# An audio tower on eight cores: new step orders, banks and load order, and two broadcast bias steps in place of four

**Profile.** One profiled execution on the slowest core, in us unless ns is written; L12 is line 12 of the kernel. 1 busy time (PEld: TensorE's weight loads), 2 busy tenths in 40 slices (PEclk: granted clock), 3 DMA queues, 4 the chain that ended last, 5 costly groups with the idle time before them and its releaser, 6 DMA issues.

```text
span 144.3 us, 2981 instructions; the slowest of 8 cores (142.8 to 144.3 us)
## 1 busy us (share of the span) xinstructions
PE 134.9 (93%) x862; PEld 113.2 (78%) x862; DVE 129.5 (90%) x342; ACT 107.5 (75%) x197; POOL 104.1 (72%) x180
## 2 busy tenths in 40 slices
...
GB/s 109 255 303 272 316 338 313 334 201 0 0 2 5 2 2 0 0 0 0 5 0 0 2 5 9 27 39 73 5 36 92 17 2 77 96 88 245 76 126 163
DMA packets 12761, 13.11 MB, mean 91 GB/s; under 512 B 9221, under 2 KB 9951, under 8 KB 12362
## 3 DMA queue, kind: packets, MB, share of 16 engines
...
## 4 chain that ended last, share of the span: by engine, by line
PE 50%; DVE 19%; POOL 10%; issue 7%; ACT 5%; DMA 5%; SPq 2%; DVEq 0%; POOLq 0%; ACTq 0%
PE up_ps L1297 10%; PE gate_ps L1297 10%; PE ring L1318 10%; DMA xT<-in_x_turned 5%; PE ring L1196 4%; PE ring L1164 3%; PE ring L1268 3%; PE ring L1288 3%; POOL rstd L481 3%; POOL zx L454 3%; DVE w_int L811 2%; DVE stats L844 2%; PE ring L1250 2%; POOL hT_lo L515 2%; DVE rows L900 2%
## 5 line engine op out<-in xcount | busy, mean ns | idle before, releaser
L1164 PE MATMUL ring<-conv_sb,xT 128*125 128x256 f32 x128 | 30.8, 394 | 0.6 <-DMA xT<-in_x_turned 0.6
L1164 PEld LDWEIGHTS ring<-conv_sb,xT 128*125 128x125 f32 x128 | 25.0, 197 | 5.2 <-DMA xT<-in_x_turned 1.3
L1066 DVE SCALAR_TENSOR_TENSOR u<-up_ps,step_up,u 125x1024 f32<-125x1024 f32 x16 | 20.3, 1271 | 0.6 <-ACT u L717 0.4
L1072 DVE TENSOR_REDUCE u_max<-u 125x1 f32<-125x1024 f32 x16 | 19.2, 1208 | 0.0
L481 POOL TENSOR_TENSOR rstd<-mv,neg_half 125x2 f32<-125x2 f32 x22 | 16.9, 773 | 2.9 <-DVE mv L851 2.8
L717 ACT ACTIVATE u<-gate_ps,step_gate 125x1024 f32<-125x1024 f32 x16 | 18.1, 1129 | 0.5 <-PE gate_ps L1297 0.3
L1297 PE MATMUL up_ps<-w_tern,qT 128*125 128x512 bf16 x64 | 16.5, 380 | 0.3 <-DVE qT L1052 0.3
L1297 PE MATMUL gate_ps<-w_tern,qT 128*125 128x512 bf16 x64 | 16.5, 380 | 0.0
L1318 PE MATMUL ring<-w_tern,uT 128*125 128x256 bf16 x128 | 16.0, 273 | 0.0
L558 POOL TENSOR_SCALAR u<-u,u_scale 125x1024 f32<-125x1024 f32 x14 | 15.7, 1122 | 0.1
L1318 PEld LDWEIGHTS ring<-w_tern,uT 128*125 128x125 bf16 x128 | 14.2, 137 | 1.1
...
## 6 DMA issues: line engine op xcount, KB each, us to landing
...
```

Source lines behind the costliest of these rows:

```text
L1066: dve.scalar_tensor_tensor(out=u[0:T, i % U_BUFS, :], in0=up_ps[0:T, :], scalar=step_up[0:T, i:i + 1], in1=u[0:T, i % U_BUFS, :], op0=ALU. ...
L1072: dve.tensor_reduce(u_max[0:T, i:i + 1], u[0:T, i % U_BUFS, :], AX_X, ALU.max, apply_absolute_value=True).then_inc(signal("u_max", i), 1)
L1164: last = pe.matmul(dst, xT[:, PAIR * p + n, j, :], conv_sb[:, j, :], start=(p == 0 and n == 0 and j == 0), stop=(p > 0 and n == PAIR - 1 a ...
```

**Timings so far.**

| | before |
|---|---|
| time, median of 3 runs | 146.85 us |
| the profiled execution's own time | 146.19 us |
| span in that profile, slowest core | 144.3 us |
| TensorE busy (matmul) | 134.9 us, 93% |
| TensorE weight load | 113.2 us, 78% |
| VectorE busy | 129.5 us, 90% |
| ScalarE busy | 107.5 us, 75% |
| GpSimd busy | 104.1 us, 72% |
| chain that ended last | PE 50%, DVE 19%, POOL 10%, issue 7%, ACT 5%, DMA 5% |

**Computes.**

```python
fused = einsum('btkc,ock->bto', xp, conv_w) + conv_b      # xp: x as (B, 125, 2, 256)
fused = layernorm(fused, ln1_g, ln1_b)
h = layernorm(gelu(fused + mean(xp, axis=2)), ln2_g, ln2_b)
a = layernorm(h)                                          # plain
scores = causal(a @ qk @ a.T / 16)
h = h + softmax(scores) @ a @ ov
x = layernorm(h)                                          # plain
gate = silu(bitlinear(x, w_gate)); up = bitlinear(x, w_up) # 256 -> 1024
h = h + bitlinear(gate * up, w_down)                      # 1024 -> 256
# bitlinear: activations rounded to 8 bits by the row's largest value,
# weights rounded to -1, 0, 1 by the mean of their absolute values
```

**Modification.** All five lists are written anew, as are the bank numbers and the order of the loads. 49 steps come to VectorE: 37 from GpSimd (among them `add_att` 2, 3 and 12 to 15, `add_ffn` 1, 4, 5, 8, 10 and 12, `q_round` 0, 3, 4, 5, 7 and 12, `hT_lo` 1 and 2, `shift_2` 3, 5 and 7, `sum_x:2`) and 12 from ScalarE (`norm_a` 2, 3, 14 and 15, `norm_3` 7 and 9, `q_int:2`, five copies out of PSUM). 22 steps leave VectorE: 16 for GpSimd (among them `sum_x` 4 and 7, `add_ffn` 9 and 13, `shift_a` 0 and 2, `u_round:14`) and 6 for ScalarE. ScalarE drops 12 scalings that the moved additions contain, and gains two. `conv:4` gets bank 3, last used by `conv:1`, in place of bank 0, last used by `conv:2`. The loads of pairs 5 and 6 go ahead of all three feed-forward weights, that of pair 7 ahead of two. The last bias parts of both sequences of a pair are made by one copy and one subtraction instead of two each.

```diff
 TENSOR_ORDER = """
-    conv:0/0 turn_x:0/1 conv:1/2 turn_x:1/3 conv:2/0 conv:3/1 turn_x:2/2 turn_x:3/3 conv:4/0 weight_total:0/2
-    conv:5/1 turn_h:1/2 conv:6/3 turn_h:0/2 make_aT:1/0 turn_x:5/1 make_v:1/2 turn_x:4/0 make_aT:0/1 make_v:0/2
...
-    turn_u:15/1 turn_u:14/3 down:13/0 down:15/2 down:14/1
+    conv:0/1 turn_x:0/2 conv:1/3 turn_x:1/2 conv:2/0 conv:3/2 turn_x:2/1 conv:4/3 turn_x:3/0 conv:5/1 turn_h:1/0
+    weight_total:0/3 turn_x:5/2 conv:6/3 turn_h:0/1 make_v:1/2 turn_x:4/1 make_aT:1/0 make_aT:0/2
...
+    turn_u:13/2 turn_u:12/1 down:9/0 turn_u:14/3 down:13/2 down:12/0 turn_u:15/3 down:14/2 down:15/0
 """
 VECTOR_ORDER = """
-    bias_parts:0 bias_left:0 bias_middle:0 bias_rest:0
-    double_ln1:0 sum_x:0 stats_1:0 stats_1:1 moments_1:0 scale_1:1 scale_1:0 add_skip:0
-    add_skip:1 stats_1:3 stats_1:2 stats_2:0 moments_1:1 stats_2:1 moments_2:0 scale_1:2 scale_2:1 scale_2:0
-    scale_1:3 add_skip:2 add_skip:3 stats_1:4 stats_1:5 stats_2:3 stats_2:2 moments_1:2 h_finish:0 moments_2:1
-    scale_2:2 scale_1:4 stats_a:1 stats_a:0 scale_1:5 moments_a:0 stats_1:7 add_skip:4 stats_1:6 add_skip:5
...
+    bias_parts:0 bias_left:0 bias_middle:0 bias_rest:0 double_ln1:0 sum_x:0 stats_1:0 stats_1:1 moments_1:0
+    scale_1:0 add_skip:0 scale_1:1 add_skip:1 sum_x:2 stats_1:2 stats_1:3 moments_1:1 scale_1:3 scale_1:2
+    stats_2:0 stats_2:1 add_skip:2 add_skip:3 moments_2:0 stats_1:5 stats_1:4 stats_2:3 moments_1:2 scale_1:4
+    scale_2:0 stats_2:2 scale_1:5 moments_2:1 scale_2:1 scale_2:3 h_finish:0 scale_2:2 stats_1:6 stats_a:0
...
 """
 SCALAR_ORDER = """
-    attn_hi:0 gelu:0 attn_hi:1 gelu:1 weight_abs:0 weight_abs:1 gelu_sum:4 gelu_sum:5 weight_abs:2 square_2:4
...
+    attn_hi:1 gelu:0 attn_hi:0 gelu:1 weight_abs:0 gelu_sum:4 gelu_sum:5 square_2:4 weight_abs:1 square_2:5
...
 """
 GPSIMD_ORDER = """
-    sum_x:1 rstd_1:0 sum_x:2 attn_lo:0 rstd_1:1 rstd_2:0 sum_x:3     rstd_1:2 attn_lo:1 rstd_2:1 center_2:2 rstd_a:0 rstd_1:3     rstd_a:1 var_eps_2:2 rstd_2:2 shift_2:2 h_scale:2 var_eps_2:3 hT_lo:1 rstd_2:3 rstd_1:5 shift_2:3
...
+    sum_x:1 rstd_1:0 attn_lo:1 rstd_1:1 attn_lo:0 sum_x:3 rstd_2:0 rstd_2:1 rstd_1:2 sum_x:4 rstd_1:3 rstd_a:1
...
 """
...
 ENGINE_OF = {step: name for name, steps in ORDERS.items() for step in steps}

 LOADS = ("conv_w0", "first_xT0", "conv_w1", "bias", "first_xT1", "b1", "ln1", "xT1", "xT2", "ln2", "qk", "ov",
-         "xT3", "xT4", "w_raw0", "w_raw1", "w_raw2", "xT5", "xT6", "xT7")
+         "xT3", "xT4", "xT5", "xT6", "w_raw0", "xT7", "w_raw1", "w_raw2")
...
                 dve.wait_ge(*done("bias_middle", 0))
                 middle = slice(BIAS_COPIES, 2 * BIAS_COPIES)
                 low = slice(2 * BIAS_COPIES, 3 * BIAS_COPIES)
-                for n in range(PAIR):
-                    dve.tensor_copy(bias_rows[middle, n, :], bias_mid[middle, :])
-                    last = dve.tensor_tensor(bias_rows[low, n, :], bias_left[low, :], bias_mid[low, :], ALU.subtract)
-                last.then_inc(signal("bias_rest", 0), 1)
+                def both_of(part, lanes):
+                    return part[lanes, :].rearrange("p (n c) -> p n c", n=1).broadcast_to([BIAS_COPIES, PAIR, C])
+
+                dve.tensor_copy(bias_rows[middle, :, :], both_of(bias_mid, middle))
+                dve.tensor_tensor(bias_rows[low, :, :], both_of(bias_left, low), both_of(bias_mid, low),
+                                  ALU.subtract).then_inc(signal("bias_rest", 0), 1)
```

More of the change, by code:

```diff
@@ L47 @@
 TENSOR_ORDER = """
-    conv:0/0 turn_x:0/1 conv:1/2 turn_x:1/3 conv:2/0 conv:3/1 turn_x:2/2 turn_x:3/3 conv:4/0 weight_total:0/2
-    conv:5/1 turn_h:1/2 conv:6/3 turn_h:0/2 make_aT:1/0 turn_x:5/1 make_v:1/2 turn_x:4/0 make_aT:0/1 make_v:0/2
-    make_scores:1/1 make_scores:0/3 turn_h:2/2 conv:7/0 turn_p:0/2 turn_p:1/3 turn_x:6/1 make_pv:0/2 make_aT:2/3
-    make_pv:1/1 make_scores:2/3 turn_h:3/2 make_v:2/0 turn_x:7/1 turn_p:2/2 make_v:3/3 make_aT:3/0 make_pv:2/2
-    turn_h:5/3 make_scores:3/0 make_aT:5/1 make_v:5/3 turn_p:3/2 turn_q:0/0 make_scores:5/1 make_up:0 turn_h:4/3
@@ L53 @@
[L53 to L57, removed]
@@ L58 @@
-    make_gate:10 turn_u:6/3 down:3/2 make_up:10 make_gate:11 down:2/0 down:4/1 turn_q:6/3 make_up:11 make_gate:12
-    down:6/3 make_up:12 down:5/0 make_gate:13 turn_q:7/2 make_up:13 down:7/3 make_gate:14 make_up:14 down:8/0
-    make_gate:15 turn_u:10/2 make_up:15 turn_u:11/1 down:9/0 turn_u:12/3 down:10/2 turn_u:13/1 down:11/3 down:12/2
-    turn_u:15/1 turn_u:14/3 down:13/0 down:15/2 down:14/1
+    conv:0/1 turn_x:0/2 conv:1/3 turn_x:1/2 conv:2/0 conv:3/2 turn_x:2/1 conv:4/3 turn_x:3/0 conv:5/1 turn_h:1/0
@@ new lines @@
+    weight_total:0/3 turn_x:5/2 conv:6/3 turn_h:0/1 make_v:1/2 turn_x:4/1 make_aT:1/0 make_aT:0/2
+    make_scores:1/1 turn_h:2/3 make_scores:0/2 turn_x:6/3 conv:7/0 turn_p:1/3 turn_p:0/2 make_v:0/1 make_aT:2/2
+    make_pv:0/1 make_scores:2/3 turn_h:3/2 make_pv:1/1 make_aT:3/2 turn_x:7/0 make_v:2/1 make_v:3/0 turn_h:5/3
+    turn_p:2/1 make_scores:3/2 make_aT:5/3 make_pv:2/1 turn_p:3/2 make_scores:5/3 turn_q:0/0 make_pv:3/2
+    make_up:0 make_gate:0 turn_p:5/1 turn_h:4/0 make_v:5/3 make_gate:1 turn_q:1/2 make_aT:4/0 make_gate:2
@@ new lines @@
+    make_up:1 make_scores:4/0 turn_h:6/1 make_pv:5/2 make_gate:3 make_up:2 make_v:4/1 make_up:3 turn_h:7/3
+    make_gate:4 turn_p:4/0 make_aT:6/3 make_gate:5 make_pv:4/2 make_up:4 make_aT:7/0 make_scores:6/2
+    make_scores:7/1 make_up:5 make_v:6/0 make_gate:6 turn_p:7/3 turn_p:6/1 make_up:6 make_pv:6/1 make_v:7/0
+    make_gate:7 turn_u:1/3 make_pv:7/1 make_up:7 turn_u:3/2 down:0/0 make_gate:8 make_up:8 down:2/0 make_gate:9
+    down:1/3 turn_u:4/0 down:3/2 make_up:9 make_gate:10 down:4/0 turn_u:6/1 make_up:10 make_gate:11 turn_q:6/2
@@ L62 @@
+    down:6/1 make_up:11 make_gate:12 down:5/0 turn_q:7/3 make_up:12 make_gate:13 down:7/2 make_up:13
+    make_gate:14 turn_u:10/2 down:8/1 make_up:14 make_gate:15 turn_u:11/3 down:10/0 make_up:15 down:11/3
+    turn_u:13/2 turn_u:12/1 down:9/0 turn_u:14/3 down:13/2 down:12/0 turn_u:15/3 down:14/2 down:15/0
 """
 VECTOR_ORDER = """
-    bias_parts:0 bias_left:0 bias_middle:0 bias_rest:0
-    double_ln1:0 sum_x:0 stats_1:0 stats_1:1 moments_1:0 scale_1:1 scale_1:0 add_skip:0
-    add_skip:1 stats_1:3 stats_1:2 stats_2:0 moments_1:1 stats_2:1 moments_2:0 scale_1:2 scale_2:1 scale_2:0
@@ L67 @@
-    scale_1:3 add_skip:2 add_skip:3 stats_1:4 stats_1:5 stats_2:3 stats_2:2 moments_1:2 h_finish:0 moments_2:1
-    scale_2:2 scale_1:4 stats_a:1 stats_a:0 scale_1:5 moments_a:0 stats_1:7 add_skip:4 stats_1:6 add_skip:5
-    scale_2:3 h_finish:1 moments_1:3 stats_a:2 stats_a:3 scale_1:7 scale_1:6 moments_a:1 sum_x:4 stats_1:8
-    add_skip:6 stats_1:9 shift_a:1 weight_mean:0 add_skip:7 moments_1:4 weight_steps:0 weight_round:1
-    weight_round:0 center_2:3 scale_1:8 stats_1:11 stats_1:10 sum_x:5 shift_a:0 h_shift:2 stats_a:5
@@ L72 @@
[L72 to L91, removed]
@@ L92 @@
-    u_max:13 down_step:9 u_top:13 u_scale:12 times_up:14 u_max:14 u_scale:13 times_up:15 u_top:14
-    down_step:10 u_max:15 u_top:15 u_scale:14 u_scale:15 down_step:14 u_round:15 u_round:14 add_ffn:9
-    down_step:12 copy_uT:15 down_step:15 copy_uT:14 add_ffn:13 add_ffn:15 add_ffn:14
+    bias_parts:0 bias_left:0 bias_middle:0 bias_rest:0 double_ln1:0 sum_x:0 stats_1:0 stats_1:1 moments_1:0
+    scale_1:0 add_skip:0 scale_1:1 add_skip:1 sum_x:2 stats_1:2 stats_1:3 moments_1:1 scale_1:3 scale_1:2
@@ new lines @@
+    stats_2:0 stats_2:1 add_skip:2 add_skip:3 moments_2:0 stats_1:5 stats_1:4 stats_2:3 moments_1:2 scale_1:4
+    scale_2:0 stats_2:2 scale_1:5 moments_2:1 scale_2:1 scale_2:3 h_finish:0 scale_2:2 stats_1:6 stats_a:0
+    stats_1:7 add_skip:5 add_skip:4 moments_1:3 h_finish:1 scale_1:6 stats_a:2 center_2:2 stats_a:1 scale_1:7
+    stats_1:8 stats_a:3 moments_a:0 moments_a:1 stats_1:9 add_skip:6 moments_1:4 add_skip:7 shift_a:1 norm_a:2
+    sum_x:5 scale_1:8 norm_a:3 scale_1:9 stats_1:10 stats_1:11 moments_1:5 weight_mean:0 scale_1:11
@@ new lines @@
+    weight_steps:0 center_2:3 scale_1:10 copy_hT:1 add_skip:11 add_skip:10 weight_round:2 hT_lo:1 stats_2:10
+    stats_1:12 stats_1:13 stats_a:5 shift_2:3 stats_a:4 stats_2:11 moments_a:2 add_skip:9 add_skip:8 moments_2:5
+    sum_x:6 stats_2:9 moments_1:6 stats_2:8 scale_1:13 scale_1:12 moments_2:4 weight_round:1 weight_ternary:2
+    neg_max:1 neg_max:0 add_skip:13 shift_2:5 weight_round:0 stats_a:7 shift_2:4 add_skip:12 hT_lo:2 stats_a:6
+    stats_1:15 moments_a:3 stats_1:14 moments_1:7 weight_ternary:1 shift_a:3 inv_sum:0 inv_sum:1
@@ new lines @@
+    weight_ternary:0 h_shift:5 add_att:0 add_att:1 stats_3:0 scale_1:15 neg_max:2 stats_a:11 stats_3:1
+    scale_1:14 stats_a:10 add_att:3 moments_a:5 moments_3:0 add_att:2 shift_a:5 add_skip:14 add_skip:15
+    stats_3:3 stats_3:2 stats_2:15 shift_3:0 inv_sum:2 stats_a:8 stats_a:9 stats_2:14 stats_2:13 stats_2:12
```

(42 more changed lines are left out.)

7 lines of the change are left out of this document (5 added, 2 removed).

**Outcome.** Change in run time: +4.0%.

| | before | after |
|---|---|---|
| time, median | 146.94 us (146.0 to 147.21, 4 runs) | 153.13 us (151.62 to 162.55, 4 runs) |
| ratio, with its 95% interval | | 1.040 (1.0335 to 1.0467) |
| the profiled execution's own time | 146.19 us | 151.62 us |
| span in that profile | 144.3 us | 149.7 us |
| TensorE / VectorE busy | 134.9 / 129.5 us | 135.6 / 134.6 us |

In many executions, that of 162.55 us among them, some cores ran at a granted clock near 0.84, so the ratios leave these executions out and the experiments compare kernels by their "core span", the median over a kernel's executions of the median span of its cores whose clock is above 0.93. The kernel before has a core span of 144.35, 144.27 and 143.75 us in the three sets of experiments, and the changed kernel 148.93 us in its own runs and 149.18 us in the third set, 5.4 us above the kernel before there.

What follows compares the result with a forecast made beforehand. TensorE was taken as the limit from about 30 us on, with gains only in the ramp before: 146.85 - 2.5 (stand) - 0.7 (slow clock) + 1.5 (VectorE's added work) = about 145.1 us, between 142.6 and 147.8 us.

Steps and rivals of the forecast that it cites:

- Part comes back, 1.5 us lost net: VectorE: moves bring about 11 us, GpSimd holds it up less; 1.5 us net of new TensorE waits, 30 to 100 us.
- the ramp: Stretch before 30 us, where TensorE is busy only 6.84 of 10 us; what can be won lies there.
- TensorE sets the end from 30 us on.: From about 30 us on TensorE is the limit, idle under 1 us in 60 to 80 us; VectorE nearly as full.
- The stand at conv:4 goes, 2.5 us, and some of the slow clock.: TensorE's 3.16 us stand at 27.14 us: about 2.5 us goes through an earlier bank, plus 0.5 to 1 us of clock.
- The bias steps save 0.3 us, worth nothing.: Ahead of the first bias matmul: some 0.3 us saved while loads are still the limit, so no gain.
- The rival that was named: VectorE's added work comes back only by half, about 5 us lands in attention: 148.5 us; slower by over 1%: 0.21.

**Why the prediction was wrong.**

The kernel was forecast at 145.1 us, 1% faster, and took 153.13 us against 146.94, outside the range of 142.6 to 147.8 us.

**The main cause.** The new lists put more steps on VectorE, which was 90% busy: 9.8 us more by summed durations, 5.1 us more of busy time. In most stretches from 20 us on VectorE was then the full engine, and TensorE waited for it. Of the 5.4 us between the two kernels (149.18 against 143.75 us, each the median span of cores at a high clock), 2.4 us are shown to come from VectorE behind the first feed-forward matmul. A run that shortened one VectorE reduction in both kernels (it leaves out 512 of its 1024 columns) and moved nothing brought the distance down to 3.0 us (146.60 against 143.62). From the end of the third `make_up` to the last one the changed kernel had taken 49.7 us and the old one 47.1; with the cut they took 46.8 and 46.6, with TensorE busy nearly throughout. In the other direction, the old kernel with only eight of the additions moved to VectorE became 3.4 us slower (147.75 against 144.35 us), partly because TensorE then waited 1.8 us for PSUM banks that VectorE's additions freed late. Of the 3.0 us that stay, 2.0 were lost before the first feed-forward matmul (76.3 against 74.3 us on the median core). There the traces point to VectorE as well, but no run isolated it. The last 1.0 us, behind that matmul, stays open.

**"Part comes back, 1.5 us lost net": this is the step that failed.** The sum gave 3.2 us to the ramp and took 1.5 us back as new waits of TensorE between 30 and 100 us. At the sixth convolution the new kernel was indeed 3.1 us ahead (29.61 against 32.72 us), and at the end it was 5.4 us behind (spans of 149.7 and 144.3 us): the term was worth 8.5 us, not 1.5, and 7.0 us on the median core of each profile, where the lead had been 1.5 us. Of the 8.5 us, 4.7 went before the first feed-forward matmul (75.7 against 74.1 us) and 3.8 behind it (74.0 us in place of 70.2). The added work had been estimated well, 11 us against 9.8 by summed durations. What was wrong is what would come back. The prediction read that a shift of VectorE took 454 ns beside GpSimd and another instruction of its form 144, and took it that fewer GpSimd instructions would give most of the 11 us back. All that VectorE was held up in the old kernel was 9.6 us, and only 1.4 us of it went. One group of shifts did fall to 151 ns; the larger one only from 408 to 335 ns. With the eight additions moved alone, VectorE's held time in the stretch that received them (the second half of the feed-forward steps) did not fall at all, 0.6 us before and after: what GpSimd gave up there had held nothing.

**Holding up also arose anew.** In that stretch of the changed kernel it rose to 1.8 us. Two small instructions that had moved from GpSimd (`q_steps:5`) took 1.15 + 0.68 us beside GpSimd, where they take 0.22 us each, directly ahead of a product that TensorE's next matmul waited for; TensorE stood 1.36 us. Two cores of the same execution bear this out: there the pair took 1.25 us in place of 1.83, and the stretch 26.8 us in place of 27.4. In the run with the shortened reduction the pair took 0.22 + 0.25 us, so about 1.4 of the 2.6 us of pace that this run gave back may be holding up and not work. Both came with the moved steps; no run separated them.

**"TensorE sets the end from 30 us on."** True of the old kernel, by a hair: from the end of the third `make_up` to that of the last it took 47.1 us with TensorE busy 47.08 and VectorE 46.15. An engine that is the limit by one microsecond in 47 stays so only as long as the next one gets nothing more. The changed kernel took 49.7 us there, with VectorE busy 49.60 and TensorE 47.67.

**"The stand at conv:4 goes, 2.5 us, and some of the slow clock."** The stand went: the fifth convolution ran from 25.50 us in place of 27.60, at full clock. But the fourth had already started 2.0 us later than before, behind two new waits of TensorE for VectorE (1.00 and 0.72 us), and the gain did not last 10 us. TensorE stood 2.92 us ahead of the transposes of pair 1, for a normalization that had moved to VectorE, and the following convolution took 4.63 us in place of 3.62 at a mean granted clock of 0.86 in 30 to 40 us. VectorE was 9.96 of 10 us busy in 20 to 30 and in 30 to 40 us: an earlier bank changes which step waits for a full engine, not how much it can do. What sets the size of this share was not isolated; the load order does not, since the changed kernel with the old one gave 1.0406 against 1.0416 of before.

**"The bias steps save 0.3 us, worth nothing."** The two steps take 0.28 and 0.68 us, where the four took 0.22 + 0.42 us twice, so 0.3 us were saved as read, while the first convolution still waits for loads. No run tried them alone.

**The rival that was named,** that the added work comes back only by half and about 5 us land in the attention stage, came close for the part that it priced: 4.7 us were lost between the sixth convolution and the first feed-forward matmul. At 148.5 us it was still too low, since it had nothing for the feed-forward half, which took 3.8 us more.

**Giving work back does not undo it.** With eight additions returned to ScalarE and GpSimd the changed kernel took about 157 us, VectorE standing 6.0 us for three of them; with only the four of the feed-forward output returned it gained nothing (1.0443 against 1.0416). So it is not true that every microsecond taken off VectorE comes back: the lists are tight enough that another place for the same work must be ordered anew. The Trainium skill, page "Perfetto Trace Analysis", section "Optimizing Scalar/DVE Operations", says that moving operations between GpSimd and VectorE might not help, since the two share a port. The traces here agree: the eight additions moved to VectorE lessened its holding up by nothing there, and the two small moved instructions were themselves held up for 1.4 us.
